# Gated bidirectional decay scan and feed-forward: the factor 1-d*d moved into the exponent of exp(k), tanhs reordered, last stores on two queues

**Profiler page.** The page is one execution under the profiler, slowest core; times in us unless marked ns, Lnnn a source line. Parts: engine busy times, 40 slices in busy tenths (PEclk is TensorE's granted clock), DMA queues, the critical chain, the costliest instruction groups (busy, mean ns, idle before and its releaser), DMA issues.

```text
span 68.0 us, 890 instructions
## 1 busy us (share of the span) xinstructions
PE 45.4 (67%) x284; PEld 39.6 (58%) x284; DVE 57.2 (84%) x90; ACT 51.1 (75%) x85; POOL 16.6 (24%) x21
## 2 busy tenths in 40 slices
PE   0030000009999196999999599999999699998600
PEld 0020000006788195887799488789998499987300
DVE  0029999999898999999999999999999795899900
ACT  3448579999998999976999999499799961944000
POOL 3002000000000004999000699910004200490000
PEclk9999999999999999999999999999999999999999
DMA  0698998999998000000000040000400000000062
GB/s 0 201 179 221 386 406 346 411 298 359 356 366 330 4 10 0 0 0 0 0 5 0 5 164 0 0 0 0 154 0 0 0 0 10 0 0 0 10 228 90
DMA packets 2887, 7.71 MB, mean 113 GB/s; under 512 B 448, under 2 KB 704, under 8 KB 2880
## 3 DMA queue, kind: packets, MB, share of 16 engines
q1 hardware_dynamic: 2592, 7.34, 31.2%
q10 hardware_dynamic: 288, 0.27, 1.2%
HBM read 4.34 MB, written 1.05 MB: 79 GB/s over the span
## 4 chain that ended last, share of the span: by engine, by line
DVE 62%; issue 10%; PE 8%; ACT 7%; DMA 5%; POOL 2%; DVEq 1%
DVE ek L374 13%; DVE fwd L368 12%; DVE hdn L427 9%; DMA chan<-chan_in 5%; PE gu L552 5%; DVE y_hi L409 4%; DVE res L450 4%; PE gu L535 3%; DVE bonus L392 3%; DVE prod L412 3%; DVE h_lo L436 2%; DVE den L389 2%; DVE rest L415 2%; DVE bonus L399 2%; ACT fwd L258 2%
## 5 line engine op out<-in xcount | busy, mean ns | idle before, releaser
L569 PE MATMUL dn<-hdn,wd 128*128 128x256 f32 (+1 forms) x64 | 14.9, 386 | 1.5 <-DVE hdn L427 1.5
L569 PEld LDWEIGHTS dn<-hdn,wd 128*128 128x128 f32 (+1 forms) x64 | 11.7, 189 | 4.0 <-DVE hdn L427 1.0
L552 PE MATMUL gu<-y_hi,wgu_hi 128*128 128x256 f32 x84 | 11.7, 295 | 0.5 <-DVE y_hi L409 0.5
L278 ACT ACTIVATE sg<-gu,gu_scale 128x256 f32<-128x256 f32 (+1 forms) x24 | 9.9, 471 | 2.7 <-PE gu L552 2.7
L552 PEld LDWEIGHTS gu<-y_hi,wgu_hi 128*128 128x128 f32 x84 | 10.8, 197 | 1.8 <-DVE y_hi L409 0.9
L427 DVE SCALAR_TENSOR_TENSOR hdn<-gu,gu_scale,sg 128x256 f32<-128x256 f32 (+1 forms) x24 | 10.5, 475 | 1.1 <-ACT sg L278 1.0
L552 PE MATMUL gu<-y_lo,wgu_hi 128*128 128x256 f32 x88 | 11.1, 282 | 0.0
L535 PE MATMUL gu<-y_hi,wgu 128*128 128x256 f32 x8 | 4.1, 671 | 10.3 <-DVE y_hi L409 10.3
L552 PEld LDWEIGHTS gu<-y_lo,wgu_hi 128*128 128x128 f32 x88 | 10.7, 188 | 0.0
L374 DVE TENSOR_TENSOR_SCAN ek<-dk,fwd 128x1028 f32<-128x1028 f32 (+1 forms) x5 | 9.3, 1865 | 0.3 <-ACT fwd L258 0.3
L368 DVE TENSOR_TENSOR_SCAN fwd<-dk,ek 128x1028 f32<-128x1028 f32 (+1 forms) x5 | 9.4, 1872 | 0.2
(11 more groups left out here) (61 smaller groups left out, 68.9 us busy)
## 6 DMA issues: line engine op xcount, KB each, us to landing
wgu<-wgu_in SPq DMA_DIRECT2D x2, 704.0 KB, 8.7
wgu_hi<-wgu SPq DMA_DIRECT2D x2, 704.0 KB, 4.8
k<-k_in SPq DMA_DIRECT2D x4, 256.0 KB, 5.3
x<-x_in SPq DMA_DIRECT2D x4, 256.0 KB, 6.5
wd<-wd_in SPq DMA_DIRECT2D x1, 768.0 KB, 6.2
wd_hi<-wd SPq DMA_DIRECT2D x1, 768.0 KB, 4.0
out<-res SPq DMA_DIRECT2D x2, 256.0 KB, 2.4
out<-res ACTq DMA_DIRECT2D x1, 256.0 KB, 2.9
```

Source lines behind the costliest of these rows:

```text
L278: nc.scalar.activation(sg[0:rows, j], gu[j][0:rows, 0], ACT.Silu, scale=gu_scale[0:rows, b, j:j + 1]).then_inc(sg_s, 1)
L552: last = nc.tensor.matmul(gu[j][:, s], w_gu[:, c, 2 * j + s], as_read(part[:, b % 2, c]), start=first and s == 0 and c == 0, stop=final an ...
L569: last = nc.tensor.matmul(dn[:, c], wd[0:rows, j, c * P:(c + 1) * P], hdn[0:rows, b % 2, j], start=j == 0 and c == 0, stop=j == NF and c = ...
```

**Old kernel.**

| | us |
|---|---|
| median of 3 runs (range) | 70.26 (70.02 to 70.46) |
| the profiled execution, and its span in the trace | 69.83, 68.0 |
| VectorE (DVE) busy | 57.2 (84%) |
| ScalarE (ACT) busy | 51.1 (75%) |
| TensorE (PE) matmuls busy | 45.4 (67%) |
| GpSimd (POOL) busy | 16.6 (24%) |

**Computes.**

```python
# x, k: (4, 256, 256) batch, time, channel; v = k; r = x; cond: (4, 64); w, u per channel
tf = sigmoid(sum(cond, -1))
decay = exp(-exp(w)) * (0.5 + 0.5 * tf)            # d, per batch and channel
ek = exp(min(k, 30)); ekv = ek * v
nf, df = forward scans  (a = a * decay + ekv, b = b * decay + ek) over time
nb, db = the same scans from the other end
euk = exp(min(u + k, 30))
num = nf + nb - ekv + euk * v
den = df + db - ek + euk
y = sigmoid(r) * (num / max(den, 1e-8)) * (0.8 + 0.2 * tf)
g = (y @ gate_w.T) * gate_s; h = (y @ up_w.T) * up_s          # 256 -> 704
out = x + ((silu(g) * h) @ down_w.T) * down_s                  # 704 -> 256
```

**Modification.** The factor in the exponent, the order of ScalarE, the stores.

For batches 1 to 3 the factor g = 1-d*d no longer multiplies the forward result. Its logarithm is the bias of exp(k), so that ek and ekv carry g from the start, and the backward scan reads the forward result as it is. Only at the last time step of each row must the decay differ, since there the carry of the forward scan into the last column has another weight: dk at T-1 is root*d with root = g**-0.5, written by GpSimd, and the decays are written by ScalarE up to T-2. Batch 0 keeps its scaling. The tanh of a batch moves from before to behind the previous batch's silus, with its addition of 1 (`gate`) behind the reciprocals. The whole of out[2] is stored by SyncE, out[3] half by SyncE and half by ScalarE.

```diff
+            pool.wait_ge(root_s, 1)
+            nc.gpsimd.tensor_tensor(edge4[:, :, :], root[:, :, :], decay4[:, :, :], ALU.mult).then_inc(edge_s, 1)
+            pool.wait_ge(edge_s, 1)
+            for b in range(1, B):
+                row_ends(b)
...
+            def row_ends(b):
+                nc.gpsimd.tensor_scalar(
+                    dk[:, b, 1:2 * ROW + 1].rearrange("p (c s t) -> p c s t", c=HC, s=2)[:, :, :, T - 1],
+                    edge4[:, :, b:b + 1].broadcast_to([P, HC, 2]), 0.25, 1.0, ALU.mult, ALU.mult).then_inc(ends_s, 1)
...
             def exp_k(b):
                 act.wait_ge(kc_s, HC + b)
-                nc.scalar.activation(ek[:, b, :, 0, 0:T], kc[:, b], ACT.Exp).then_inc(ek_s, 1)
+                for c in range(HC):
+                    nc.scalar.activation(ek[:, b, c, 0, 0:T], kc[:, b, c], ACT.Exp,
+                                         bias=log_gain[:, c, b:b + 1]).then_inc(ek_s, 1)
...
             reciprocals(0)
+            nc.scalar.activation(log_gain[:, :, :], gain[:, 1], ACT.Ln, bias=gain_guard[:, 0:1]).then_inc(lgain_s, 1)
+            act.wait_ge(lgain_s, 1)
+            nc.scalar.activation(root[:, :, :], log_gain[:, :, :], ACT.Exp, scale=-0.5).then_inc(root_s, 1)
             exp_k(1)
             weight_lows(wgu[:, 1], wgu_s[1], 1)
             decays(1)
...
             decays(2)
-            scale_forward(1, 0)
-            scale_forward(1, 1)
             weight_lows(wd, wd_s, HC)
             act.preload_act_table_set("silu_and_others")
+            tanhs(1)
             for b in range(1, B):
-                tanhs(b)
                 for j in range(NJ):
                     silu(b - 1, j)
+                if b + 1 < B:
+                    tanhs(b + 1)
                 act.preload_act_table_set("natural_log_exp_and_others")
                 reciprocals(b)
                 if b + 1 < B:
-                    scale_forward(b + 1, 0)
-                    scale_forward(b + 1, 1)
+                    gate(b + 1)
...
-            act.wait_ge(res_s, HC * (B - 1))
-            act.dma_start(out[:, B - 2], res[:, B % 2]).then_inc(out_s[B % 2], 16)
+            act.wait_ge(res_s, HC * B)
+            act.dma_start(out[:, B - 1, 1], res[:, (B - 1) % 2, 1]).then_inc(out_last_s, 16)
...
             def backward(b, n=0):
-                dve.wait_ge(scaled_s, HC * b + c1)
+                if b == 0:
+                    dve.wait_ge(scaled_s, c1)
+                else:
+                    dve.wait_ge(fwd_s, scans_before(b + 1))
...
-            for b in range(B - 2):
+            for b in range(B - 1):
                 sp.wait_ge(res_s, HC * (b + 1))
                 sp.dma_start(out[:, b], res[:, b % 2]).then_inc(out_s[b % 2], 16)
-            for c in range(HC):
-                sp.wait_ge(res_s, HC * (B - 1) + c + 1)
-                sp.dma_start(out[:, B - 1, c], res[:, (B - 1) % 2, c]).then_inc(out_last_s, 16)
+            sp.wait_ge(res_s, HC * (B - 1) + 1)
+            sp.dma_start(out[:, B - 1, 0], res[:, (B - 1) % 2, 0]).then_inc(out_last_s, 16)
```

More of the change, by code:

```diff
@@ L23 @@
 LN_GUARD = 1e-30
+GAIN_GUARD = 1e-16
 C_W, C_U = 0, HC
@@ L65, in build @@
         guard = sb("guard", [P, 1])
+        gain_guard = sb("gain_guard", [P, 1])
         tf = sb("tf", [P, 2, B])
@@ L71, in build @@
         gain = sb("gain", [P, 2, HC, B])
+        log_gain = sb("log_gain", [P, HC, B])
+        root = sb("root", [P, HC, B])
+        edge4 = sb("edge4", [P, HC, B])
         gu_scale = sb("gu_scale", [P, B, 2 * NJ])
@@ L115, in build @@
         wsum_s, wcross_s, flag_s = sem("wsum_ready"), sem("wcross_ready"), sem("flag_ready")
+        lgain_s, root_s, edge_s, ends_s = (sem("log_gain_ready"), sem("gain_root_ready"), sem("edge_ready"),
+                                           sem("row_ends_ready"))
         kc_s, dk0_s, dk1_s, dk_s = sem("k_clamped"), sem("dk0_ready"), sem("dk0_second_ready"), sem("dk_ready")
@@ L187, in _ @@
             nc.gpsimd.memset(guard[:, :], LN_GUARD).then_inc(guard_s, 1)
+            nc.gpsimd.memset(gain_guard[:, :], GAIN_GUARD).then_inc(guard_s, 1)
             def weigh_values(b):
-                pool.wait_ge(ek_s, HC + b)
+                pool.wait_ge(ek_s, HC * (b + 1))
                 nc.gpsimd.tensor_tensor(ek[:, b, :, 1, 0:T], ek[:, b, :, 0, 0:T], k[:, b],
                                         ALU.mult).then_inc(ekv_s, 1)
+            def row_ends(b):
+                nc.gpsimd.tensor_scalar(
+                    dk[:, b, 1:2 * ROW + 1].rearrange("p (c s t) -> p c s t", c=HC, s=2)[:, :, :, T - 1],
+                    edge4[:, :, b:b + 1].broadcast_to([P, HC, 2]), 0.25, 1.0, ALU.mult, ALU.mult).then_inc(ends_s, 1)
             def gated(b):
@@ L242, in tanhs, with gate @@
                 nc.scalar.activation(th[:, b], x[:, b], ACT.Tanh, scale=0.5).then_inc(th_s, 1)
-                if b >= 2:
-                    act.wait_ge(th_s, b + 1)
-                    nc.scalar.activation(th[:, b], th[:, b], ACT.Identity, bias=ones[:, 0:1]).then_inc(gate_s, 1)
+            def gate(b):
+                act.wait_ge(th_s, b + 1)
+                nc.scalar.activation(th[:, b], th[:, b], ACT.Identity, bias=ones[:, 0:1]).then_inc(gate_s, 1)
             def decays(b):
                 nc.scalar.activation(
-                    dk[:, b, 1:2 * ROW + 1].rearrange("p (c s t) -> p c s t", c=HC, s=2)[:, :, :, 0:T],
-                    decay4[:, :, b:b + 1].unsqueeze(3).broadcast_to([P, HC, 2, T]), ACT.Copy,
+                    dk[:, b, 1:2 * ROW + 1].rearrange("p (c s t) -> p c s t", c=HC, s=2)[:, :, :, 0:T - 1],
+                    decay4[:, :, b:b + 1].unsqueeze(3).broadcast_to([P, HC, 2, T - 1]), ACT.Copy,
                     scale=0.25).then_inc(dk_s, 1)
@@ L262, in reciprocals @@
                 if b == 0:
-                    act.wait_ge(guard_s, 1)
+                    act.wait_ge(guard_s, 2)
                 act.wait_ge(den_s, b + 1)
@@ L352, in weigh_values @@
             def weigh_values(b):
-                dve.wait_ge(ek_s, HC + b)
+                dve.wait_ge(ek_s, HC * (b + 1))
                 nc.vector.tensor_tensor(ek[:, b, :, 1, 0:T], ek[:, b, :, 0, 0:T], k[:, b],
@@ L366, in forward @@
                     dve.wait_ge(dk_s, b)
+                    dve.wait_ge(ends_s, b)
                 c0, c1 = scans(b)[n]
```

**After the run.** Run time stayed within half a per cent, down by 0.46%.

| | before | after |
|---|---|---|
| median of 20 runs (range), us | 70.27 (69.75 to 70.55) | 69.88 (69.43 to 70.21) |
| ratio after to before, 95% interval | | 0.9954 (0.9935 to 0.9973) |
| profiled execution, and its span, us | 69.83, 68.0 | 69.49, 67.7 |
| ScalarE busy, us | 51.1 | 48.5 |
| VectorE busy, us | 57.2 | 57.1 |

The gain is real and small: by the ratio 0.32 us of 70.27, between 0.19 and 0.46. The median lies within the stated range; of the two terms of the forecast, 0.3 and 0.4 us, only the first came. Ratios and their intervals leave out two of the twelve executions of the kernel with the scaling left out, 70.86 and 71.11 us, which were over 1.5% above its fastest and count as slow.

A forecast was written before the change was run, and what follows sets the result against it. VectorE was taken to bound the kernel from the landing of k to about 50 us. The sum was 70.26 - 0.3 - 0.4 = 69.56, rounded up to 69.6 us, range 69.1 to 70.3 with 8 in 10.

The forecast's parts named there:

- the two terms of the forecast, 0.3 and 0.4 us: 0.3 us from VectorE's wait for the forward scaling, 0.4 us from the last stores at the end, both as gains.
- only batch 1's wait counts: Removed scalings, 1.34 us of ScalarE per batch: only VectorE's 0.3 us wait is on the path; batches 2 and 3 give nothing.
- the additions stay off the path: ScalarE before the second batch's exponential: about 0.6 us added, weight check near 16.85, still ahead of the matmuls at 17.22.
- the order of the tanhs is worth nothing: Later ScalarE: matmuls from 27.3 to 50.1 us and the silus set the pace, so moving the tanhs gains nothing more.
- Batch 3's y_hi kept its wait for the reciprocal: Batch 3's y_hi on VectorE: keeps its 0.31 us wait and only moves along by the 0.3 us.
- the new order of the stores gives 0.4 us: Last stores: ScalarE issues the last at once, instead of SyncE's second issue of 997 ns; gain 0.4 us.
- The larger store, said to go off earlier: End of the kernel: SyncE's larger store goes off earlier behind the change, within the 0.4 us expected of the stores.

**Why the prediction was half right.**

**The main cause** of the 0.32 us (0.19 to 0.46) is one wait of VectorE between batch 1's two scans, for ScalarE's scaling of the forward result. It was 0.30 us of idle time, and 0.37 from the start of one instruction to the next. VectorE paces the kernel there, so it moved up everything behind it: batch 3's y_hi by 0.38 us and the last results by 0.40. With 0.33 us of extra work put back on VectorE at that place and nothing else, the kernel took 70.05 us, ratio to before 0.999 (0.9959 to 1.0021) where the changed kernel has 0.9954 (0.9935 to 0.9973), and the last results started 0.30 us later.

**That only batch 1's wait counts: right.** The forecast was that of three scalings of 1.34 us on ScalarE one had 0.3 us on the path and two had none. With the scalings of batches 2 and 3 put back the kernel took 69.90 us, ratio 0.9949, the same as without them. The term was given as 0.30 and measured 0.37, since a wait also takes away the overlap with which VectorE's next instruction starts.

**That the additions stay off the path: right, and their size slightly low.** They were put at 0.6 us of ScalarE and delayed the weight check by 0.75 (16.24 to 16.99; 0.69 against the landing of k, which was 0.06 later), which TensorE asked for at 17.27. The kernel before, with the scaling left out, none of the additions, and a copy of 1.04 us on ScalarE to keep TensorE's timing, took 69.71 us, ratio 0.9933 (0.9907 to 0.996), which overlaps the changed kernel's 0.9935 to 0.9973; its last results started 0.02 us from the changed kernel's. But they are off the path only because the scaling went: with the additions kept and only batch 1's scalings put back, the kernel took 71.43 us, for VectorE then waited 0.36 us for the scaling, 0.72 for a tanh and again for the silus. In the kernel before that tanh had ended only 0.28 us before it was wanted (25.36 against 25.64).

**That the order of the tanhs is worth nothing: right.** With it undone the kernel took 69.79 us and its last results started 0.06 us from the changed kernel's; ScalarE waits 1.1 to 4 us for TensorE ahead of those silus either way. Batch 3's y_hi kept its wait for the reciprocal, as was forecast: 0.31 us before, 0.34 after.

**That the new order of the stores gives 0.4 us: wrong, this is the step that failed.** The reason given was that SyncE's second issue took 997 ns and ScalarE's 353. But that issue started at 64.77 us, 0.03 after the last result (64.74), and ScalarE's starts at 64.43, 0.03 after 64.40: neither queue made the store wait. The larger store, said to go off earlier, did not either: it started 0.02 to 0.03 us behind its results both times. And the long issue did not hold back the landing: before, the store issued in 332 ns landed 2.6 us after its start and the one issued in 997 ns 2.8; after, ScalarE's, issued in 354 ns, took 2.8 as well. With only the stores of the changed kernel put back in the old order the kernel took 69.83 us, ratio 0.9954, and from the last results to the end it was 4.15 us, against 4.13 before and 4.17 with the new order. The row to read was the start of the last issue beside the end of what it waits for. The Trainium skill, page "DMA: Bandwidth & Descriptors", section "Anatomy of one DMA — SWDGE (gpsimd) path", which is on transfers that GpSimd issues, puts most of a transfer's fixed time on the confirmation that the last byte has landed in memory, and little on issuing. These stores are SyncE's and ScalarE's; that they landed equally late, 2.8 us after issues of 354 and 997 ns, fits with it, but no run here shows what the 2.8 us consist of.

So the sum of 0.7 us was 0.37 of a wait and nothing from the stores. The range held the result, the forecast size did not.

**What to carry to other kernels.**

A removed operation is worth the wait that it ends on the pacing engine, read from the row of that wait, and not its own duration: here 4 us of ScalarE gave 0.37. Before expecting a gain from moving a store to another queue, compare the start of its issue with the end of the instruction it waits for; where they are 0.03 us apart, as here, the queue holds nothing back. And after making a helping engine faster, look at what ran ahead because of it: a matmul group that finishes earlier leaves a longer gap before the next.

**What the runs showed of the hardware that was not expected.**

Taking work away cost time by way of TensorE's clock. With only the scaling left out, TensorE's idle time before batch 0's down matmuls was 1.92 us; the granted clock then fell to 0.50, 1.2 GHz of 2.4, for some three microseconds, the 24 matmuls took 7.32 us instead of 5.63, and the kernel measured 70.12 us. With a copy of 1.04 us put on ScalarE the gap was 1.18 us, the clock stayed at 1.00, and it measured 69.71. The intervals of the two ratios (0.9947 to 1.001, 0.9907 to 0.996) overlap, so what the fall costs is not sharp; but the executions of the kernel with the scaling left out that had a mean granted clock of 0.968 to 0.974 all took 70.16 us or more, and those with 0.983 to 0.995 all took 70.16 or less. With batch 1's scaling put back into the changed kernel there was a gap of 2.24 us, the clock fell before it was over, and 22 matmuls took 4.12 us instead of 2.84; after gaps of 1.49 us, in two kernels, the clock stayed up. The length of the idle time alone does not settle it: behind the last matmul, where TensorE has nothing more to do, the clock fell after 1.9 us in the changed kernel's profile and after 4.1 us in that of the kernel before. Such a late fall costs nothing, and part of the spread of the changed kernel's mean granted clock, 0.979 to 1.000, lies there. The Trainium skill, page "TensorE: Matmul & The Clock Gate", section "What's actually happening", says that the throttled clock is the default state and that activity releases it; the fall behind the idle gap agrees.

The duration of an issue on SyncE's queue went with what stood before it: 0.33 us for the first of the last stores, 0.97 to 1.10 for one of 128 KB behind one of 128 KB, 1.34 to 1.96 behind one of 256 KB. In the five profiles with the new order the landing moved with it: where that issue took 1.34 and 1.45 us the store landed 2.6 and 2.7 us after its start, at 1.75 us 3.0, at 1.93 and 1.96 us 3.2. But ScalarE's store, whose issue took 0.35 us in all five, landed later along with it, after 2.7, 2.8, 3.1, 3.3 and 3.3 us, and so did the store of 256 KB issued ahead of both in 0.33 us, after 2.9, 3.0, 3.2, 3.4 and 3.5. A long issue there went with late landings of all three stores; that it causes them is not shown, and what does stays open. Left open too is whether the new order of the stores costs a little: from the last results to the end it was 4.12 to 4.25 us in four profiles with the old order, and 4.11 to 4.68 in five with the new one. By the measured times no cost shows: the changed kernel takes 69.88 us with the new order and 69.83 with the old.
